# Halving the chunks of a recurrent layer and shifting one half of its state by half a step

## What was changed

The chunk has 16 steps instead of 32, so that its 8 sequences x 16 steps fill 128 partitions and the glue works on one tile of 128 tokens where it had two. The glue is spread over three turns ahead of a chunk's steps and three behind them. The order of VectorE and ScalarE inside a step changes: half 1 runs half a step behind half 0. The router gets its exponentials from a tanh on ScalarE instead of a power on GpSimd, the two powers of the key norms are split, FFN tiles go in pairs, four of the five weight matrices get their scales folded in by GpSimd during the first chunks, and normalized keys are loaded with one DMA instead of eight.

```diff
-    CH = 32
-    GR = CH // 2
+    CH = P // B
@@ keys, SyncE
-                for b in range(B):
-                    own = slice(b * NB * IG, (b + 1) * NB * IG)
...
+                sync.dma_start(kn_ring[:, :, :].rearrange("p t j -> p (t j)"),
+                               kn_d[c].rearrange("b n t j -> (b n) (t j)")
+                               .unsqueeze(1).to_broadcast([B * NB, IG, CH * N])).then_inc(kn_in, 16)
@@ GpSimd
-                nc.gpsimd.tensor_tensor(lexp[:, :, :].rearrange("p b n -> p (b n)"), e_base[:, 0:BH * NB],
-                                        ld[:, :, :].rearrange("p b n -> p (b n)"), ALU.pow).then_inc(lexp_ready, 1)
+            def key_norms(part, c):
+                cols = slice(part * (NB // 2), (part + 1) * (NB // 2))
...
+                nc.gpsimd.tensor_tensor(nrm[:, cols], ss[:, cols], plus_half[:, cols], ALU.pow).then_inc(nrm_ready, 1)
@@ ScalarE, in a step
-                        keep(0, k, p)
-                        if v > 1:
-                            squash(1, v - 1)
-                        squash(0, v)
-                        keep(1, k, p)
-                    act_between(p, k)
+                        if v > 1:
+                            squash(1, v - 1)
+                        else:
+                            keep(0, 0, 0)
+                    act_between(p, k)
+                    if real(k):
+                        squash(0, v)
+                        keep(1, k, p)
+                        if v < T:
+                            keep(0, *divmod(v, CH))
@@ ScalarE, between
+                if real(k - 2):
+                    if p == 3:
+                        norm_apply(NORM_X1, x1n[:, :], x1[:, (k - 2) % X1R], x1n_ready, k - 2)
+                    if p == 4:
+                        copy_x1nT(k - 2)
+                    if p in (6, 7):
+                        gate(p - 6, k - 2)
+                    if p in (11, 12):
+                        gelu(g1, h1_psum, g1_ready, p - 11, k - 2)
...
+                if real(k - 1):
+                    if p == 5:
+                        sq_tanh_of(k - 1)
@@ VectorE, in a step
                         product(0, k, p)
                         if g:
-                            outer_product(1, g - 1)
-                        retrieve(0, k, p)
-                        if g:
                             add_decayed(1, g - 1)
-                        outer_product(0, g)
+                        retrieve(0, k, p)
                     dve_between(p, 0, k)
-                        add_decayed(0, g)
+                        outer_product(0, g)
                         if g:
                             blend(1, g - 1)
-                    dve_between(p, 1, k)
+                        add_decayed(0, g)
                         product(1, k, p)
-                        blend(0, g)
+                    dve_between(p, 1, k)
                         retrieve(1, k, p)
+                        blend(0, g)
+                        outer_product(1, g)
@@ TensorE, the order of a turn
+                if real(k - 1):
+                    sum_q(k - 1)
+                if real(k - 2):
+                    transpose_x1n(k - 2)
+                    gate_up(k - 2)
+                if real(k + 1):
+                    turn_r(k + 1)
+                if real(k + 2):
+                    transpose_xn(k + 2)
+                    project_in(k + 2)
+                if real(k - 1):
+                    project(k - 1)
+                if real(k - 2):
+                    hidden1(0, k - 2)
+                if real(k + 2):
+                    project_kq(k + 2)
+                if real(k - 2):
+                    hidden1(1, k - 2)
+                    hidden2(0, k - 2)
+                if real(k + 2):
+                    project_vb(k + 2)
+                if real(k - 2):
+                    hidden2(1, k - 2)
+                    down(k - 2)
```

More of the change, by code:

```diff
@@ new lines, in sandwich @@
+        xn = sb("xn", P, D)
+        xnT = sb("xnT", P, P)
+        sg = sb("sg", P, P)
+        xpT = sb("xpT", P, P)
+        kq_st = sb("kq_st", P, KQ)
+        ksq = sb("ksq", P, NB, N)
+        kn_st = sb("kn_st", P, NB, N)
+        vb_st = sb("vb_st", P, 2, P)
+        beta_th = sb("beta_th", P, P)
+        ss = sb("ss", P, NB)
+        nrm = sb("nrm", P, NB)
+        nrm_eps = sb("nrm_eps", P, NB)
+        rnrm = sb("rnrm", P, NB)
+        lmax = sb("lmax", P, 1)
+        less_half = sb("less_half", P, 1)
@@ new lines, in sandwich @@
+        lth = sb("lth", P, NB)
+        lgap = sb("lgap", P, NB)
+        lexp = sb("lexp", P, NB)
+        lsum = sb("lsum", P, 1)
+        lsrec = sb("lsrec", P, 1)
+        over = sb("over", P, NB, NB)
+        beats = sb("beats", P, 1 + NB * (2 * NB + 1))
+        uw = sb("uw", P, NB)
+        usum = sb("usum", P, 1)
+        usum_e = sb("usum_e", P, 1)
+        urec = sb("urec", P, 1)
+        r_tok = sb("r_tok", P, NB, 3)
+        r_st = sb("r_st", 3 * NB, P)
+        kn_ring = sb("kn_ring", P, CH, N)
@@ L118, in sandwich @@
         G = sb("G", P, NI, N)
[L119 to L123, removed]
+        Pq = sb("Pq", P, 2, N, CH, NI)
+        sq_th = sb("sq_th", P, CH, NI)
         bo = sb("bo", P, NI, CH)
         bo_own = sb("bo_own", P, NI, B, CH)
[L126 to L134, removed]
-        g2 = u
[L136 to L143, removed]
+        yn = sb("yn", P, D)
+        x1 = sb("x1", P, X1R, D)
+        x1n = sb("x1n", P, D)
+        x1nT = sb("x1nT", P, P)
+        gate_th = sb("gate_th", P, PAIRS, 2 * P)
+        gate_t = sb("gate_t", P, PAIRS, 2 * P)
+        up = sb("up", P, PAIRS, 2 * P)
+        u = sb("u", P, MH, P)
+        g1 = sb("g1", P, MH, P)
+        g2 = u
+        on = sb("on", P, D)
+        o_st = sb("o_st", P, D)
+        cst = sb("cst", P, 4, 6)
+        cmv = sb("cmv", P, 4, 2)
+        var_eps = sb("var_eps", P, 4)
+        crs = sb("crs", P, 4)
+        shift = sb("shift", P, 4)
         PS = ctx.enter_context(nc.psum_tensor("PS", [P, 8, 512], F32))
@@ L152, in sandwich, with tile_of @@
         U = [PS[:, X0 + h, 2 * HI * N:3 * HI * N].rearrange("p (i j) -> p i j", j=N) for h in range(2)]
[L153 to L160, removed]
+        lgap_rec = PS[:, X0, 3 * HI * N:3 * HI * N + NB]
+        wins = PS[:, X0, 3 * HI * N + NB:3 * HI * N + 2 * NB]
+        kn_bank = [PS[:, K0 + par, :].rearrange("p (t j) -> p t j", j=N) for par in range(2)]
+        sq_acc = PS[:, SQ, 0:CH * NI]
+        sq_a = PS[:, SQ, CH * NI:2 * CH * NI]
+        sq_b = PS[:, SQ, 2 * CH * NI:3 * CH * NI]
+        psX = PS[:, SQ, 0:P]
+        psKQ = PS[:, SQ, 0:KQ]
+        psV = PS[:, SQ, 0:P]
+        psBeta = PS[:, SQ, P:2 * P]
+        psR = PS[0:3 * NB, YO, 0:P]
+        psY = PS[:, YO, 0:D]
+        psO = PS[:, YO, 0:D]
+        psT = PS[:, FB, 0:P]
         HALF = [slice(h * HI, (h + 1) * HI) for h in range(2)]
-        consts_set = sem("consts_set")
+        def tile_of(bank, i):
+            return PS[:, bank, i * P:(i + 1) * P]
         ident_loaded = sem("ident_loaded")
@@ L205, in sandwich @@
         kn_in = sem("kn_in")
[L206 to L211, removed]
+        q_in = [sem(f"q_in{i}") for i in range(2)]
+        vb_in = [sem(f"vb_in{i}") for i in range(2)]
+        r_in = [sem(f"r_in{i}") for i in range(2)]
+        filled = sem("filled")
+        kn_banked = sem("kn_banked")
         blended = [sem(f"blended{h}") for h in range(2)]
@@ new lines, in _ @@
+            SCALE_AT = ((0, 7), (0, 8), (0, 9), (0, 11), (0, 12), (0, 13), (0, 15), (1, 2), (1, 3), (1, 4), (1, 5), (1, 7),
+                        (1, 8), (1, 9), (1, 11), (1, 13), (2, 3), (2, 4), (2, 5), (2, 7))
+            def pool_between(p, k):
+                if real(k + 1):
+                    if p == 0:
+                        key_norms(1, k + 1)
+                    if p == 1:
+                        keys_normalized(k + 1)
+                    if p == 6:
+                        refill(k + 1)
+                if real(k - 2):
+                    if p == 2:
+                        inv_sqrt(NORM_X1, k - 2)
+                    if p == 8:
+                        up_product(0, k - 2)
+                    if p == 9:
+                        up_product(1, k - 2)
+                if real(k - 3):
+                    if p == 3:
+                        inv_sqrt(NORM_O, k - 3)
+                    if p == 5:
+                        result(k - 3)
+                if real(k + 3) and p == 10:
+                    inv_sqrt(NORM_IN, k + 3)
+                if real(k - 1):
@@ L535, in _ @@
-            for k in range(-1, NC + 2):
+                        residual(k - 1)
+                if real(k + 2) and p == 14:
+                    key_norms(0, k + 2)
+                if (k, p) in SCALE_AT:
+                    scale_weights(SCALE_AT.index((k, p)))
+            for k in TURNS:
                 for p in range(CH):
-                    if stepped(k):
+                    if real(k):
                         decay(0, k, p)
                     pool_between(p, k)
```

(232 more changed lines are left out.)

938 lines of the change are left out of this document (341 added, 597 removed).

## The program it belongs to

```python
# x: (8, 512, 128); 4 blocks, each with a 32x32 state per sequence; hidden width 512
x = x + layernorm(attn(layernorm(x)))
x = x + layernorm(ffn(layernorm(x)))

def attn(x):                      # a recurrence over 512 steps
    xf = silu(x @ W_in.T)
    logits, k, v, beta, q = ...   # products of xf; beta = sigmoid(xf @ W_beta.T + b_beta)
    def step(S, (logits_t, k_t, v_t, beta_t, q_t)):
        mask = 1 for the two largest of the 4 logits
        sm = softmax(logits_t)
        uw = mask * sm; uw = uw / (uw.sum() + 1e-8)
        kn = k_t / (norm(k_t) + 1e-6)
        delta = v_t - einsum('bnij,bnj->bni', S, kn)
        S_upd = tanh(beta_t[..., None] * S + delta[..., :, None] * kn[..., None, :])
        S_new = (1 - uw) * S + uw * S_upd
        Sq = einsum('bnij,bj->bni', S_new, q_t)
        out_t = einsum('bn,bnd->bd', sm, Sq * Sq * sigmoid(Sq))
        return S_new, out_t
    return out @ W_out.T

def ffn(x):                       # ternary weights, one scale per output column
    h = silu(x @ w1.T * w1_s) * (x @ w2.T * w2_s)
    h = gelu(h @ h1.T * h1_s)
    h = gelu(h @ h2.T * h2_s)
    return h @ w3.T * w3_s
```

## The kernel as it stood

| what | value |
|---|---|
| measured, median of 3 | 1393.09 us |
| profiled execution, its own time | 1397.12 us |
| its span | 1395.2 us |
| VectorE (DVE) busy | 1260.4 us, 90% |
| GpSimd (POOL) busy | 957.0 us, 69% |
| ScalarE (ACT) busy | 837.3 us, 60% |
| TensorE (PE) busy | 832.1 us, 60% |
| granted TensorE clock, mean | 0.811 of full speed |

### Its profile

The page is one execution under the profiler, slowest core; times in us unless marked ns, Lnnn a source line. Parts: engine busy times, 40 slices in busy tenths (PEclk is TensorE's granted clock), DMA queues, the critical chain, the costliest instruction groups (busy, mean ns, idle before and its releaser), DMA issues.

```text
span 1395.2 us, 22673 instructions
## 1 busy us (share of the span) xinstructions
PE 832.1 (60%) x4384; PEld 719.0 (52%) x4384; DVE 1260.4 (90%) x6035; ACT 837.3 (60%) x2646; POOL 957.0 (69%) x1898
## 2 busy tenths in 40 slices
PE   1134265667476765657566566656756674766676
PEld 0023164656466564556556465545645563565664
DVE  1999999999999999999999999999999999999610
ACT  1556666666666666666666666665666666666422
POOL 2667767676777777777777777777776777766511
PEclk9996577879778788868888787978888787887898
DMA  2320202002020201102020110202020020200000
GB/s 71 103 52 5 52 5 46 19 10 52 10 55 5 55 10 18 43 10 55 7 53 10 29 36 6 56 9 52 9 44 21 7 54 10 52 5 5 5 4 8
DMA packets 98269, 40.35 MB, mean 29 GB/s; under 512 B 79056, under 2 KB 92624, under 8 KB 98128
## 3 DMA queue, kind: packets, MB, share of 16 engines
q1 hardware_dynamic: 98128, 38.91, 11.5%
HBM read 27.68 MB, written 9.11 MB: 26 GB/s over the span
## 4 chain that ended last, share of the span: by engine, by line
DVE 66%; POOL 14%; issue 14%; PE 4%; SPq 1%; DMA 1%; ACT 0%; DVEq 0%; POOLq 0%; ACTq 0%
DVE S L746 20%; DVE delta L722 15%; DVE PS L735 10%; DVE Pk L716 10%; DVE PS L728 6%; POOL bS L431 4%; POOL Pq L423 4%; PE PS L1060 2%; POOL lexp L479 2%; POOL nrm L468 2%; POOL crs L437 2%; DVE cst L769 1%; PE PS L1014 1%; DVE cmv L777 1%; DVE minus_mean L782 1%
## 5 line engine op out<-in xcount | busy, mean ns | idle before, releaser
L431 POOL TENSOR_TENSOR bS<-S,vb_ring 128x128 f32<-128x128 f32 x1024 | 416.1, 406 | 315.9 <-DVE S L746 315.9
L558 ACT ACTIVATE PS<-PS 128x128 f32<-128x128 f32 x1024 | 268.3, 262 | 431.5 <-DVE PS L735 428.1
L553 ACT ACTIVATE G<-S,r_ring 128x128 f32<-128x128 f32 x1024 | 408.5, 399 | 33.8 <-DVE S L746 30.2
L423 POOL TENSOR_TENSOR Pq<-S,q_ring 128x256 f32<-128x256 f32 x512 | 376.4, 735 | 1.0 <-DVE S L746 1.0
L746 DVE SCALAR_TENSOR_TENSOR S<-PS,r_ring,G 128x128 f32<-128x128 f32 x1024 | 349.7, 342 | 3.7 <-issue 2.3
L1014 PE MATMUL PS<-Pq,ident 128*128 128x128 f32 x2048 | 280.3, 307 | 112.8 <-POOL Pq L423 108.5
L1014 PEld LDWEIGHTS PS<-Pq,ident 128*128 128x128 f32 x2048 | 277.1, 223 | 119.5 <-POOL Pq L423 114.7
L735 DVE TENSOR_TENSOR PS<-PS,bS 128x128 f32<-128x128 f32 x1024 | 296.1, 289 | 22.7 <-POOL bS L431 13.7
L716 DVE TENSOR_TENSOR Pk<-S,PS 128x128 f32<-128x128 f32 x1024 | 286.7, 280 | 21.4 <-POOL Pk L413 14.0
L728 DVE TENSOR_TENSOR PS<-delta,PS 128x128 f32<-128x128 f32 x1024 | 291.6, 285 | 0.1
L722 DVE TENSOR_REDUCE delta<-Pk 128x4 f32<-128x132 f32 x1024 | 286.0, 279 | 0.0
(11 more groups left out here) (95 smaller groups left out, 870.2 us busy)
## 6 DMA issues: line engine op xcount, KB each, us to landing
q_ring<-q_scratch SPq DMA_DIRECT2D x16, 512.0 KB
kn_ring<-kn_scratch SPq DMA_DIRECT2D x128, 64.0 KB
vb_scratch<-vb_st SPq DMA_DIRECT2D x32, 128.0 KB, 2.6
vb_ring<-vb_scratch SPq DMA_DIRECT2D x16, 256.0 KB, 6.9
x_in<-x_dram SPq DMA_DIRECT2D x32, 64.0 KB
kn_scratch<-kn_st SPq DMA_DIRECT2D x32, 64.0 KB, 1.9
bo_own<-bo SPq DMA_DIRECT2D x128, 16.0 KB, 1.9
out_dram<-o_st SPq DMA_DIRECT2D x32, 64.0 KB
```

The source lines that it names most:

```text
L423: nc.gpsimd.tensor_tensor(Pq[:, s // GR, :, s % GR, :].rearrange("p j i -> p i j"), S[:, s % SR], q_ring[:, c % 2, s].unsqueeze(1).to_broa ...
L431: nc.gpsimd.tensor_tensor(bS[:, HALF[h]], S[:, (s - 1) % SR, HALF[h]], vb_ring[:, c % 2, 1, HALF[h], s].unsqueeze(2).to_broadcast([P, HI, N]),
L553: nc.scalar.activation(G[:, HALF[h]], S[:, (s - 1) % SR, HALF[h]], ACT.Copy, scale=r_ring[:, c % 2, 1, s:s + 1]).then_inc(G_ready[h], 1)
L558: nc.scalar.activation(U[h], pre[h], ACT.Tanh).then_inc(U_ready[h], 1)
```

## On the chip

Slower: a run takes 3.2% more time than it did.

The changed kernel takes 1441.14 us, the median of 4 runs (1437.64 to 1442.28), against 1395.16 us for the kernel before in the same rounds. The ratio is 1.0325, with a 95% interval of 1.0296 to 1.0355. The forecast was 1366 us.

A forecast was written before the change was run, and what follows sets the result against it. The prediction took VectorE to bound the kernel wherever the recurrence runs. Head 35 + bare steps 1203 + glue 75 + end 53 gave 1366 us, with 1338 to 1395 us in 8 of 10 cases.

The forecast's parts named there:

- A bare step stays at 2.35 us: Recurrence: a step without glue keeps its 2.35 us under the new order, so 512 steps take 1203 us.
- Glue on VectorE, 75 us without waits: Inside the steps: some 37 VectorE instructions per 16 steps replace 57 per 32; estimated 75 us against 74, no gain.
- the long powers leave GpSimd: Glue: the long powers no longer run on GpSimd, one reason given for 75 us instead of 96 at old prices.
- The ends, forecast at 35 us ahead of the steps and 53 us behind them: Before the first and after the last step: head 35 us for 37, end 53 us for 79.
- the likeliest case: Whole kernel: head, steps, glue and end sum to 1366 us; chance of faster by over 0.3% put at 0.77.
- the way to the other side: Small chunks' glue costs as much as large ones', ScalarE's copies between tanhs delaying VectorE: 147 us, 1438 in all; slower 0.15.
- the rivals' chances: Whole kernel's time: within 0.3% of the kernel before 0.08, slower 0.15, against 0.77 for faster by over 0.3%.

## Review

### Why the prediction was wrong

**The main cause.** The kernel got 3.25% slower (1441 for 1395 us) because ScalarE, which takes its instructions in a fixed order, now meets two pieces of glue before TensorE has their data: the copy of the transposed x1n (the normalized input of the FFN) at step 4 of a chunk, and the first GELU at step 11. Both stand between the two tanhs of a step and so hold up the recurrence: VectorE's blends sit idle for 73.8 us behind the tanh in the changed kernel (38.7 us of it behind the copy, 34.1 us behind the GELU), and for 1.3 us in the kernel before. With the copy moved a single step later, and nothing else, the kernel took 1392.0 us. With TensorE's first hidden tiles put ahead of its output projection on top of that, 1387.5 us; with this reordering alone, 1437.8 us.

**It is the combination.** Chunks of 16 with the rebuilt glue but the old order inside a step took 1370.3 us; the half-step shift with chunks of 32 took 1374.4 us. Each half of the change alone is a gain of 1.4 to 1.8%, and both together are a loss. In the steps (from first to last blend) the small chunks with their glue cost 11 us (1288.1 for 1277.0), the shift saves 18 us, and together they cost 84. The link between them is ScalarE's wait for TensorE. Inside the steps ScalarE waits for TensorE 120.9 us in the changed kernel, 28.5 us with chunks of 16 and the old order, 0.3 us with chunks of 32 and the shift, and not at all in the kernel before.

TensorE's group of 32 read-out products is not new: it comes once in 16 steps in both kernels, and takes 9.6 us for 8.8. New is what stands behind it. The kernel before transposes x1n just ahead of such a group, and ScalarE's copy finds it ready. In its timeline:

```profile
740.48 0.64 PE L1039 MATMUL PS<-ident,x1n 128*128 128x128 f32 x2
...
743.36 0.37 ACT L621 ACTIVATE x1nT<-PS 128x256 f32<-128x256 f32 x1
```

The changed kernel transposes x1n behind the group, which ends 12.4 us into a turn (the 16 steps of one chunk, about 42 us). The shift moves ScalarE's glue from behind the second tanh to ahead of it; ScalarE comes to the copy of step 4 at 10.4 us instead of 12.0 us, and the tanh of half 0 stands behind it. With ScalarE's glue put back behind the tanhs and VectorE's order left shifted, the kernel took 1388.7 us. As far as these runs show, the shift runs into the new place of the glue, and not into the number of chunks as such; no run put the transpose back ahead of the group. The Trainium skill, in "PSUM — Partial Sum Buffer", section "Engine vs sequencer instructions", has the queues of ScalarE, VectorE and GpSimd as strictly first in, first out. The trace agrees: a tanh whose input was complete at 714.08 us started at 716.21 us, behind a copy that had waited 2.58 us.

**A bare step stays at 2.35 us: right.** The forecast took a step without glue to cost what it had cost. Two blends of half 0 with nothing in the slots between them are 2.35 us apart in the changed kernel.

**Glue on VectorE, 75 us without waits: about right.** Steps of 1361.1 us less 512 x 2.35 = 1203 us leave 158 us. Less the 73.8 us of idle behind the tanh that is 84 us. The term was 9 us too small. 17 us of the 84 are one slow instruction, which the section on the hardware tells of. The forecast also had the long powers leave GpSimd; only the router's did, and the key norms' stayed there, as two of 0.70 us for one of 1.64.

**The ends, forecast at 35 us ahead of the steps and 53 us behind them: right in kind.** The end took 55.2 us for 81.0. The last FFN's two hidden layers took 5.44 and 3.81 us for 8.83 and 7.14 us. In the changed kernel's timeline:

```profile
1423.61 5.44 PE L1046 MATMUL PS<-u,h 128*128 128x128 f32 x32 [2.16 <-POOL u L453]
...
1429.61 3.81 PE L1046 MATMUL PS<-g,h 128*128 128x128 f32 x32 [0.56 <-ACT g L643]
```

The head took 24.2 us where I had put 35: it got 13 us shorter, not 2. Eight key loads, issued one behind the other, had taken 5.22 us of it, and the one in their place takes 0.56 us to issue; no run tells the rest apart.

**The step that failed** is the sum of the likeliest case, 35 + 1203 + 75 + 53 = 1366 us, with no term for waits of ScalarE on TensorE. These waits cost 73.8 us of idle blends, nearly all of the 75 us between the forecast and the measured time. The forecast named such a wait, at that copy and behind those products, but only as the way to the other side, with a chance of 0.15 for a slower kernel. It priced glue and stalls there at 147 us (they were 158) and the whole at 1438 us (it was 1441), and that agreement is luck: the 147 us were the old cost of a chunk times 32, worked out from no wait, and nearly half of the real stalls stood behind the GELU, which it did not name. The profile before and the new order would have given a warning. The read-out products are 280.3 us in 32 groups there, 8.8 us each, and in the changed kernel a group can only start behind GpSimd's last product of the chunk, about one step of 2.49 us into the turn (it was 2.65 us). By this estimate the group ends past 11 us, while step 4 of ScalarE's glue is due from 4 x 2.49 = 10 us on (10.4 us measured). I had the place and not the arithmetic, and the rivals' chances came from feeling.

### What to carry to other kernels

Where an engine of fixed order does both the recurrence and the glue, work out for each glue operation when it is reached and when its input is done, both from the start of the turn, and give it a step of slack. Moving it inside a step counts as well: 1.2 to 1.6 us earlier was enough here to undo two gains. When two changes go in together, time each one alone: here 1370 and 1374 us stood behind a 1441. And a late producer has to be moved with its consumers: putting one TensorE group ahead of another only moved the wait (1437.8 us).

### What the runs showed of the hardware

**One small VectorE operation takes 0.22 or 0.77 us, and the long time goes with a product of GpSimd beside it.** The softmax write of 128x4 values (r_tok, from lexp) has a mean of 753 ns in the changed kernel and 220 ns in the kernel with the old order inside a step; both run it 32 times, so this is 17 of the 71 us between the two. The step in which it stands (step 5) takes 3.04 us in the changed kernel, and 2.48 us with the old order in the turns where nothing waits there, so the 0.53 us seem to be lost in full. It was as slow, 752 to 755 ns, in each run of 16-step chunks with VectorE's shifted order. Views of that line in the changed kernel and then of one place of its timeline:

```profile
L885 DVE TENSOR_SCALAR r_tok<-lexp,lsrec x32: 222/770/775, 14.2 to 1316.5; 128x4 f32<-128x4 f32 x32
```

```profile
718.33 0.41 POOL L425 TENSOR_TENSOR bS<-S,vb_ring 128x128 f32<-128x128 f32 x1 [0.55 <-DVE S L766]
...
718.68 0.77 DVE L885 TENSOR_SCALAR r_tok<-lexp,lsrec 128x4 f32<-128x4 f32 x1
718.69 0.73 POOL L416 TENSOR_TENSOR Pq<-S,q_ring 128x256 f32<-128x256 f32 x1
719.36 0.28 DVE L742 TENSOR_REDUCE delta<-Pk 128x4 f32<-128x132 f32 x1
```

And the same line with the old order inside a step:

```profile
L881 DVE TENSOR_SCALAR r_tok<-lexp,lsrec x32: 217/220/224, 14.2 to 1245.9; 128x4 f32<-128x4 f32 x32
```

In the changed kernel it starts while GpSimd's bS is still running (until 718.74 us), GpSimd's product with q comes next, and the operation ends 0.03 us behind that product (719.45 and 719.42 us). The one time that no GpSimd operation runs beside it, at 14.2 us, it takes 0.22 us there too. With the old order it starts at 682.59 us, just ahead of a GpSimd operation, and takes 0.22 us. The Trainium skill, in "SBUF — State Buffer", section "SBUF: two separate sides", describes a port pair that VectorE in a two-port mode and GpSimd share as an exclusive lock for a whole instruction. The two durations fit that; no run here moved this instruction alone.

**What stays open.** At chunks of 16 the difference of 71 us between the two orders is more than covered by 61 us of tanh waits (73.8 less 12.5) and 17 us of this instruction, with 7 us the other way. Some 5 of these 7 us lie in steps 13 and 15, which take 2.55 and 2.40 us (medians) with the old order and 2.43 and 2.35 us with the shift; the rest is not placed. Nor is it shown why VectorE's short gaps shrink with the shift at 32 steps, beyond the 10.4 us of shorter waits for bS.
